# Attention in groups of four heads: where maxima, masks, bias and VectorE's steps stand in the pass over a sequence

## What was changed

- The 44 S banks of a sequence are taken in four units of 11, one for each group of four heads; the S banks run 6 banks ahead of the group in whose T banks they are needed, over the whole pass, so those of the next sequence begin in the third group. Each group's maxima are split, transposed (8 rows), evacuated and sent by four DMAs by themselves. The stacking DMAs of the next sequence stand between those of the maxima.
- The last PV of a sequence, its head transposes, output projection, layernorm and routing come later than before, the end of the routing two passes later. VectorE's rotation, layernorm and routing steps stand in other slots between the reductions.
- The causal mask of a T bank was one 512-wide matmul that opened the bank; now the scores open it, and a 128-wide matmul masks each diagonal square.
- The output bias was added to the residual by GpSimd; now two one-row matmuls (bias split into a high and a low part) open the output projection's bank.
- S banks use the 96 rows of the keys kept for the T banks; the two separate copies KS are gone.

```diff
-QUARTER_BANKS = S_BANKS // 4
+UNIT_BANKS = S_BANKS // GROUPS
+LEAD = 6
...
-        def banks_of(g, k):
-            at = T_BANKS * g + k - S_FIRST
-            if at < 0:
-                return range(0)
-            return range(min(S_BANKS, S_BANKS * at // S_SLOTS), min(S_BANKS, S_BANKS * (at + 1) // S_SLOTS))
+        BANKS = [bank for u in range(GROUPS) for bank in unit_banks(u)]
+        def banks_of(s, par, a, g, k):
+            at = T_BANKS * g + k
+            for n in range(UNIT_BANKS + LEAD + UNIT_BANKS * at // T_BANKS,
+                           UNIT_BANKS + LEAD + UNIT_BANKS * (at + 1) // T_BANKS):
+                if n < S_BANKS:
+                    yield s, par, n
+                elif a:
+                    yield s + 1, 1 - par, n - S_BANKS
...
+            def maxima_in(b, par, g):
+                sp.wait_ge(mt_sb, GROUPS * b + g + 1)
+                for r in range(4):
+                    sp.dma_start(QQ[par][96 + r:97 + r, 2 * g:2 * g + 2, :].bitcast(F32),
+                                 mT[2 * r:2 * r + 2, :].bitcast(F32)).then_inc(m_in, 16)
...
+            def step(s, par, a, d, d2, ln):
+                maxima_in(s, par, 1)
                 if a:
                     stack(s + 1, 1 - par, 0)
                     stack(s + 1, 1 - par, 1)
+                maxima_in(s, par, 2)
                 if d:
-                    store(s - 1)
+                    store_x2(s - 1)
+                maxima_in(s, par, 3)
+                if d:
+                    store_xn2(s - 1)
                 if a:
-                    maxima_in(s + 1, 1 - par)
-            def store(b):
+                    maxima_in(s + 1, 1 - par, 0)
...
-                for one in range(2):
-                    dve.tensor_scalar(KS[one][:, :], khl[:, :].bitcast(F32), cst[:, C_SA + one:C_SA + one + 1], None,
-                                      ALU.mult).then_inc(ks_s, 1)
...
-            def split_maxima(b):
-                dve.wait_ge(s_max, S_BANKS * b + S_BANKS)
+            def split_maxima(b, g):
+                dve.wait_ge(s_max, S_BANKS * b + UNIT_BANKS * (g + 1))
+                settle(dve, b)
                 if not (isinstance(b, int) and b == 0):
-                    dve.wait_ge(mt_full, b)
-                dve.tensor_copy(nsplit[:, :, 0:H], nmax[:, :, :]).then_inc(nsplit_s, 1)
-                dve.wait_ge(nsplit_s, 2 * b + 1)
-                dve.tensor_tensor(nsplit[:, :, H:2 * H], nmax[:, :, :], nsplit[:, :, 0:H].bitcast(F32),
-                                  ALU.subtract).then_inc(nsplit_s, 1)
+                    dve.wait_ge(mt_full, GROUPS * (b - 1) + g + 1)
+                most = nmax[:, :, 4 * g:4 * g + 4].rearrange("p q (a o) -> p q o a", o=2)
+                hi = nsplit[:, g, :, 0:4].rearrange("p q (o a) -> p q o a", o=2)
+                lo = nsplit[:, g, :, 4:8].rearrange("p q (o a) -> p q o a", o=2)
+                dve.tensor_copy(hi, most).then_inc(nsplit_s, 1)
+                dve.wait_ge(nsplit_s, 2 * (GROUPS * b + g) + 1)
+                dve.tensor_tensor(lo, most, hi.bitcast(F32), ALU.subtract).then_inc(nsplit_s, 1)
...
+                dve.tensor_copy(bo_parts[96:128, 0, :], bob[96:128, :]).then_inc(bo_split, 1)
+                dve.wait_ge(bo_split, 1)
+                dve.tensor_tensor(bo_parts[96:128, 1, :], bob[96:128, :], bo_parts[96:128, 0, :].bitcast(F32),
+                                  ALU.subtract).then_inc(bo_split, 1)
+                for n in range(UNIT_BANKS + LEAD):
                     maxima(0, n)
-                split_maxima(0)
-
...
+                        for b, p, n in banks_of(s, par, a, g, k):
+                            maxima(b, n)
+                            if n % UNIT_BANKS == UNIT_BANKS - 1:
+                                split_maxima(b, n // UNIT_BANKS)
+                        at = (g, k)
+                        if d2 and at == (0, 0):
+                            route_counts(s - 2)
+                        if d2 and at == (0, 3):
+                            route_gates(s - 2)
+                        if d2 and at == (0, 9):
+                            route_places(s - 2)
+                        if a and at == (0, 4):
+                            turn(s + 1, 0, 0, P)
+                        if a and at == (0, 5):
+                            turn(s + 1, 1, 2, 96)
+                        if a and at == (0, 6):
+                            add_one(s + 1, 0, 0, P)
+                            split_q(s + 1, 0, 0)
+                        if a and at == (0, 7):
+                            turn(s + 1, 2, 1, P)
+                        if a and at == (0, 8):
+                            add_one(s + 1, 1, 2, 96)
+                        if a and at == (1, 0):
+                            split_k(s + 1, 1 - par)
+                        if a and at == (1, 3):
+                            add_one(s + 1, 2, 1, P)
+                            split_q(s + 1, 2, 1)
+                        if d and at in ((1, 1), (1, 2), (1, 4), (1, 5)):
+                            normalise(s - 1, (1, 2, 4, 5).index(k))
+                        if ln and at in ((2, 0), (2, 1)):
+                            ln_stats(0, s + 2, par, k)
+                        if d and at in ((2, 3), (2, 4)):
+                            residual(s - 1, k - 3)
+                            ln_stats(1, s - 1, 1 - par, k - 3)
+                        if d and at in ((2, 7), (2, 8)):
+                            ln_apply(1, s - 1, k - 7)
+                        if ln and at in ((3, 1), (3, 2)):
+                            ln_apply(0, s + 2, k - 1)
+                        if d and at == (3, 4):
                             route_first(s - 1)
+                        if d and at == (3, 5):
                             route_first_end(s - 1)
+                        if d and at == (3, 7):
                             route_second(s - 1)
+                        if d and at == (3, 8):
                             route_second_end(s - 1)
...
+                    pe.matmul(S[n % 3][:, w * i:w * i + w], QQ[par][0:96, h // 2, P * qt:P * qt + P],
+                              KK[par][h % 2][0:96, 0:w], start=True, stop=True)
...
+            def max_rows(b, g, free):
+                n = GROUPS * b + g
+                pe.wait_ge(nsplit_s, 2 * n + 2)
+                if not (isinstance(n, int) and n == 0):
+                    pe.wait_ge(mt_sb, n)
+                free()
                 for i in range(QT):
-                    last = pe.transpose(M[0][0:2 * H, P * i:P * i + P], nsplit[:, i, :].bitcast(F32), ident)
+                    last = pe.transpose(M[0][0:8, P * i:P * i + P], nsplit[:, g, i, :].bitcast(F32), ident)
...
             def soft_bank(s, par, g, k):
                 n = T_BANKS * g + k
+                if k == 0:
+                    pe.wait_ge(m_in, 64 * (GROUPS * s + g) + 64)
                 if not (isinstance(s, int) and s == 0 and n < 2):
                     pe.wait_ge(exps, GROUPS * T_BANKS * s + n - 1)
                 bank = TT[k % 2]
-                at = CB_T if 4 <= k < 8 else CB_T + 3 * P
-                mask = cstb[:, at:at + T]
-                if k >= 8:
-                    mask = cstb[:, at:at + 2 * P].unsqueeze(1).broadcast_to([P, 2, 2 * P])
-                pe.matmul(bank[:, :], identb, mask, start=True, stop=True)
                 if k < 4:
-                    last = soft_part(par, bank, 0, 4 * g + k, 0)
+                    soft_part(par, bank, 0, 4 * g + k, 0)
+                    diagonals = ((0, P),)
                 elif k < 8:
                     soft_part(par, bank, 0, 4 * g + k - 4, 1)
-                    last = soft_part(par, bank, 3 * P, 4 * g + k - 4, 3)
+                    soft_part(par, bank, 3 * P, 4 * g + k - 4, 3)
+                    diagonals = ((0, P), (3 * P, T))
                 else:
                     soft_part(par, bank, 0, 4 * g + 2 * (k - 8), 2)
-                    last = soft_part(par, bank, 2 * P, 4 * g + 2 * (k - 8) + 1, 2)
+                    soft_part(par, bank, 2 * P, 4 * g + 2 * (k - 8) + 1, 2)
+                    diagonals = ((0, P), (2 * P, 3 * P))
+                for lo, hi in diagonals:
+                    last = pe.matmul(bank[:, lo:hi], identb, cstb[:, CB_T:CB_T + P], start=False, stop=True,
+                                     skip_group_check=True)
                 last.then_inc(t_full, 1)
...
             def output(b, u):
                 pe.wait_ge(ott_sb, KD * b + 2)
+                pe.wait_ge(bo_split, 2)
+                settle(pe, b)
+                for part in range(2):
+                    pe.matmul(M[u][:, :], khl[96:97, 0:P], bo_parts[96:97, part, :].unsqueeze(1).broadcast_to([1, 2, D]),
+                              start=(part == 0), stop=False, skip_group_check=True)
                 for j in range(2):
                     for k in range(KD):
                         at = P * (2 * u + j)
                         last = pe.matmul(M[u][:, D * j:D * j + D], oT2[:, k, at:at + P], wo[:, k, :],
```

(199 more changed lines are left out.)

195 lines of the change are left out of this document (58 added, 137 removed).

## The computation

```python
def attention(x, Wq, bq, Wk, bk, Wv, bv, Wo, bo):       # x: layernormed, (8, 512, 256)
    q = rope((x @ Wq + bq).reshape(B, T, 16, 16).transpose(0, 2, 1, 3))
    k = rope(x @ Wk + bk)
    v = x @ Wv + bv
    att = jnp.einsum('bhqd,bkd->bhqk', q, k) / jnp.sqrt(16)
    att = jax.nn.softmax(jnp.where(causal, att, -inf), axis=-1)
    out = jnp.einsum('bhqk,bkd->bhqd', att, v).transpose(0, 2, 1, 3).reshape(B, T, C)
    return out @ Wo + bo

def ffn(x, W1, b1, W2, b2, Wr, br):                      # x: layernormed rows
    scores = x @ Wr + br                                 # top 2 of 8, softmax over these two
    h = gelu(einsum('td,edp->etp', x, W1) + b1)
    y = einsum('etp,epd->etd', h, W2) + b2
    return einsum('te,etd->td', router_weights, y)

x = x + attention(layernorm(x), ...)
x = x + ffn(layernorm(x), ...)
```

## Where the time went without the edit

| | |
|---|---|
| time, median of 3 runs | 1203.82 us (1203.38 to 1204.63) |
| profiled execution, its own time | 1201.34 us |
| profiled execution, span | 1199.6 us |
| TensorE (PE) busy | 1033.9 us, 86% |
| VectorE (DVE) busy | 770.4 us, 64% |
| ScalarE (ACT) busy | 497.9 us, 42% |
| GpSimd (POOL) busy | 368.7 us, 31% |

### Profiler output for the unedited kernel

The page is one execution under the profiler, slowest core; times in us unless marked ns, Lnnn a source line. Parts: engine busy times, 40 slices in busy tenths (PEclk is TensorE's granted clock), DMA queues, the critical chain, the costliest instruction groups (busy, mean ns, idle before and its releaser), DMA issues.

```text
span 1199.6 us, 24365 instructions
## 1 busy us (share of the span) xinstructions
PE 1033.9 (86%) x6849; PEld 801.3 (67%) x6903; DVE 770.4 (64%) x1688; ACT 497.9 (42%) x955; POOL 368.7 (31%) x381
## 2 busy tenths in 40 slices
PE   3779899797898979989883299999999999999996
PEld 1546565564655646566543189898989898898995
DVE  5966766776767777787325275757575757556553
ACT  1034444344343444434450055454445444544542
POOL 3000102103012040210222544545454545454542
PEclk9779999998999999989896599999999999999998
DMA  7241020210202112020001232333232323322211
GB/s 232 53 136 25 22 71 3 53 36 16 77 4 53 36 24 69 4 62 28 21 19 35 86 98 42 73 68 102 39 102 39 101 37 72 74 35 33 42 31 15
DMA packets 51415, 65.02 MB, mean 54 GB/s; under 512 B 10592, under 2 KB 40098, under 8 KB 51092
## 3 DMA queue, kind: packets, MB, share of 16 engines
q1 hardware_dynamic: 35364, 46.30, 12.8%
q0 software_dynamic: 15984, 17.86, 9.2%
HBM read 33.91 MB, written 18.02 MB: 43 GB/s over the span
## 4 chain that ended last, share of the span: by engine, by line
PE 63%; DVE 17%; issue 8%; DMA 4%; ACT 4%; SPq 2%; DVEq 1%; POOL 1%; ACTq 0%; POOLq 0%
PE S L1488 13%; PE PV L1510 7%; PE S L1510 7%; PE S L1289 6%; PE PV L1340 6%; PE T L1306 5%; PE T L1229 4%; DVE nmax L842 3%; PE T L1319 3%; PE M L1229 3%; PE M L1364 2%; PE M L1260 2%; PE S L1291 2%; DMA out<-yrow,slot_now 2%; PE M L1372 1%
## 5 line engine op out<-in xcount | busy, mean ns | idle before, releaser
L632 ACT ACTIVATE prob<-T 128x512 f32<-128x512 f32 x320 | 189.1, 598 | 262.0 <-PE T L1306 260.2
L842 DVE TENSOR_REDUCE nmax<-S 128x1 f32<-128x384 f32 (+3 forms) x352 | 208.7, 635 | 72.1 <-PE S L1291 70.9
L1488 PE MATMUL S<-W,xgT 128*128 x852 | 217.5, 404 | 9.5 <-DVE xgT L1165 8.5
L1289 PE MATMUL S<-KS,Q 128*128 128x384 f32 (+3 forms) x512 | 165.9, 387 | 38.5 <-DMA Q<-qlo 18.7
L1306 PE MATMUL T<-Q,K 128*128 128x384 f32 (+3 forms) x512 | 188.0, 437 | 10.1 <-DMA Q<-mT 10.1
L725 ACT ACTIVATE hTs<-hT 128x512 fp32r<-128x512 f32 x142 | 88.7, 624 | 251.4 <-DVE hT L1193 251.4
L1488 PEld LDWEIGHTS S<-W,xgT 128*128 128x128 f32 x852 | 156.9, 190 | 44.7 <-issue 13.7
L574 POOL DMA_INDIRECT out<-yrow,slot_now x71 | 114.8, 1617 | 168.7 <-DVE yrow L1182 158.1
L1193 DVE TENSOR_TENSOR hT<-T,biasT 128x512 f32<-128x512 f32 x142 | 91.3, 684 | 115.8 <-PE T L1229 115.8
L492 POOL TENSOR_TENSOR rstd<-veps,minus_half 128x4 f32<-128x4 f32 x16 | 16.4, 1027 | 422.6 <-DVE veps L757 422.6
L1289 PEld LDWEIGHTS S<-KS,Q 128*128 128x128 f32 x512 | 105.4, 209 | 49.5 <-issue 27.1
(11 more groups left out here) (156 smaller groups left out, 1380.1 us busy)
## 6 DMA issues: line engine op xcount, KB each, us to landing
raw<-in_L_ffn_W SPq DMA_DIRECT2D x16, 1024.0 KB, 4.9
Q<-qhi SPq DMA_DIRECT2D x128, 64.0 KB, 2.0
xres<-in_L_attn_x SPq DMA_DIRECT2D x8, 512.0 KB, 4.6
Q<-qlo SPq DMA_DIRECT2D x64, 64.0 KB, 2.0
out<-xres SPq DMA_DIRECT2D x8, 512.0 KB, 2.9
xn_rows<-xh SPq DMA_DIRECT2D x8, 512.0 KB, 2.9
xg<-xn_rows,tok_now POOLq DMA_INDIRECT x71
out<-yrow,slot_now POOLq DMA_INDIRECT x71
```

Of the source, the lines that this page charges most:

```text
L632: act.activation(prob[:, k, :], TT[k % 2][:, :], ACT.Exp).then_inc(exps, 1)
L842: dve.tensor_reduce(nmax[:, qt, h:h + nh], S[n % 3][:, 0:nh * w].rearrange("p (h w) -> p h w", h=nh), AX.X, ALU.max, negate=True).then_inc ...
L1289: pe.matmul(S[n % 3][:, w * i:w * i + w], QQ[par][:, h // 2, P * qt:P * qt + P], KS[h % 2][:, 0:w], start=True, stop=True)
L1488: last = pe.matmul(S[c][:, :], xgT[par][rows][:, P * k:P * k + P], Wf[:, bass.ds(2 * WE * half + WE * part + F * k + 512 * c, 512)], start ...
```

## On the chip

New time over old: 1.0567, so slower.

The changed kernel takes 1270.92 us (median of 4 runs, 1268.17 to 1274.21) where the kernel before takes 1203.6 us (4 runs): a ratio of 1.0567, 95% interval 1.0541 to 1.0593, slower by 67 us. The profiled execution has a span of 1266.4 us against 1199.6.

What follows compares the result with a forecast made beforehand. The prediction held the attention bound by TensorE together with the order of its work. Passes 49 plus prologue 15, minus last pass 10 and tail 6, gave 48 us less: 1156 us, 1120 to 1188 eight times in ten.

Steps and rivals of the forecast that it cites:

- A pass at 68 us in place of 75: Attention: one pass over a sequence was expected to take 68 us instead of 75.0, 7 saved in each of seven passes.
- floor of 61: Attention: the least time of a pass, about 61 us, with VectorE's 57 busy us leaving little slack.
- 3 us in each of four groups: Strongest opposing case: each group's maxima chain stops TensorE 3 us more than allowed; time near 1250 us, slower given 0.09.
- Masks on the diagonal squares: T banks: narrower masks on 16 long banks at 0.17 us and 24 others at 0.11 give back 5.3 us.
- Bias matmuls and four rounds of transposes: TensorE in a pass: the added bias matmuls and transposes of maxima cost an estimated 2.5 us.
- The latency at the head of the pass: Projection, rotation and stacking DMAs in sequence leave the path; TensorE's idle time allows at most some 10.8 us a pass.
- The prologue: Before the passes: 17 score banks instead of 44, 27 fewer reductions, saving about 15 us.
- The last pass: The 27 reductions taken from the prologue move into the last pass and cost some 10 us there.
- The tail: After the attention: the routing of one more sequence lands here, costing some 6 us.
- The 49 us forecast for the passes: Attention: 7 us saved in each of seven passes, 49 us of the total gain.

## Looking back

### Why the prediction was wrong

The forecast was 1156 us, 48 less; measured were 67 more. The main cause of the measured outcome is the place of one group's maxima on SyncE's DMA queue. In the changed kernel the four DMAs that bring the third group's maxima to TensorE stand behind the twelve that stack the next sequence's second half of heads. TensorE stood still before the third group for 2.4 to 7.2 us in seven of eight passes, 36.4 us in all. With the maxima put ahead of the stack, and nothing else changed, the kernel took 1221.08 us: 50 of the 67 us went.

- **A pass at 68 us in place of 75** (72.5 before, counted from one pass's first transposes of maxima to the next's over seven passes): it takes 81.3 us, 62 us more over seven passes. This is the step that failed. The prediction had named the chain of a group's maxima through ScalarE and four DMAs, allowed 7 us a pass above its floor of 61 for it and VectorE together, and put more than that among the unlikely, as 3 us in each of four groups. The order on the shared queue, which stands in the diff, was put at nothing: a short transfer that is needed soon waits there behind a batch that waits for VectorE itself. In one pass the third group's maxima were ready at 240.89 us and went out at 248.30, behind a batch that could start only when VectorE's step had ended at 236.79. Three groups hardly wait; the third does.
- **The price of a gap.** The sum priced idle time as idle time. Up to the last PV, the matmul that ends the attention, TensorE stands idle 18.9 us more than before, but loses 44.0 us more to its clock (busy time, each microsecond times one less the granted clock): in or right behind all seven gaps the granted clock goes from 1.00 to 0.50 (2.4 to 1.2 GHz) and stays there for 6 to 9 us of the work that follows. With the gaps filled by matmuls that serve nothing, and the DMAs in the same order, the loss to the clock fell by 24 us and the time from 1270.92 to 1242.86. The Trainium skill, "TensorE: Matmul & The Clock Gate", section "HAM oscillation — how this bites in real kernels", describes a matmul kernel that is re-throttled by its DMA wait at every tile. This trace agrees, with a granted clock of 0.50 behind the 7.23 us gap.
- **Masks on the diagonal squares, 5.3 us a pass, 42 in all.** Mis-sized: the narrow masks alone, in the kernel before, took 9.4 us of work off TensorE (1.2 a pass), and the time stayed (1205.21 us, ratio 0.9985 to 1.0028), since the loss to the clock rose by 12.4 in the profiled execution. One 0.28 us interval, of another kind of bank, had been taken as the price; in the changed kernel a long part with its narrow mask takes 0.36 us, so 0.09 us are saved, not 0.17.
- **Bias matmuls and four rounds of transposes, 2.5 us a pass of cost.** All of the change but the masks adds 10.5 us of work (505.96 us against 495.43 with the masks alone), 1.3 a pass; no run takes the two apart.
- **The latency at the head of the pass, up to 10.8 us each time.** It does leave the path: the first score banks of the next sequence no longer wait for the stacked heads (11.6 us of TensorE's waits between 60 us and the last PV before, none in the changed kernel). Even with the queue's order mended, TensorE idles 84.9 us up to the last PV against 95.2 before, so 10 us were won in the whole attention. In the first half of a pass VectorE now does the rotation between the reductions, and TensorE waits for it there instead (in one pass of the changed kernel 1.9, 2.5 and 0.6 us, for score banks and normalised heads).
- **The prologue, 15 us less:** near, 13.5. **The last pass, 10 more:** 15.4. **The tail, 6 more:** 2.8.
- **What is left.** With the queue's order mended the kernel is still 17.5 us (medians, 1221.08 to 1203.6) slower than before. In the attention of its profiled execution TensorE idles 10 us less, loses 19 us more to the clock, and has 3 us more work; the tail is 7 us longer in that profile (1218.7 - 638 against 573.6). Two waits at the third group are left too, 3.72 and 3.29 us; with the stack moved back once more, behind the fourth group's maxima, the kernel took 1224.12 us and the two waits were still there. Why the clock falls more often was not settled: moving the router's 8-column matmuls away from the 32-column PV behind them left the loss as it was (46.4 against 45.0 us), and three falls of the clock still came within 4 us of the router's start, without an idle gap.

The 49 us forecast for the passes were thus a sum of idle time and mask work. The first shrank to 10 us, the second to nothing in the time, and a queue that stood in no term of the sum took 50.

### What to carry to other kernels

When transfers are cut into smaller ones, write down for every shared queue what stands ahead of each piece and what that piece waits for: a small DMA with a near deadline goes before a large batch with a far one. Count a gap of TensorE with the clock behind it; here nearly half of what the mended order gave back came from the clock (25 of the 54 us of idle time and clock that went in the attention). Split a profile into idle, clock and work at full clock before pricing a saving: work that is taken off TensorE in a stretch that also idles may come back as a lower clock.

### What the runs showed of the hardware that was not expected

Taking work away lowered the clock: narrow masks in the otherwise unchanged kernel cut 9.4 us of work and raised the loss to the clock from 25.9 to 38.4 us in the profiled executions, with the idle time within 1 us. Over all runs the mean granted clock was 0.936 to 0.949 with the narrow masks and 0.946 to 0.952 without. And the clock fell without an idle gap. The changed kernel's timeline of TensorE, then its steps of 1 us:

```profile
276.71 1.95 PE L1377 MATMUL M<-wr,xT 128*128 128x8 f32 x16
278.60 1.22 PE L1339 MATMUL PV<-prob,V 128*32 128x384 f32 x16
```

```profile
278.00:279.00 1.00, 1.00 (x14) 0.79 (x18) 0.00 (x1) 0.00 (x0) 0.00 (x0) 1.00 0.00 0
279.00:280.00 1.00, 1.00 (x17) 0.47 (x10) 0.00 (x0) 0.00 (x0) 0.00 (x0) 0.69 0.00 0
280.00:281.00 1.00, 1.00 (x5) 0.71 (x5) 0.00 (x0) 0.11 (x1) 0.00 (x0) 0.50 0.00 0
```

TensorE is busy throughout these steps, with matmuls of 8 columns and then of 32 output columns ahead of the fall, and the clock is at 0.50 until 286 us. Which property of this work the clock answers to is not shown.

An order of DMAs on one queue also binds where the transfers have nothing to do with each other: maxima that were ready at 240.89 us went out at 248.30, since twelve DMAs of another sequence stood ahead of them in SyncE's program. The Trainium skill, "DMA: Bandwidth & Descriptors", section "Anatomy of one DMA — SWDGE (gpsimd) path", says that DMA engines do not wait on semaphores, the issuing sequencer does. This trace agrees: SyncE's first DMA of that batch starts at 236.82, 0.03 us behind the end of the VectorE step that it waits for, and what stands behind it in the program starts later still.
